# One list by time for both layers, skip terms on ScalarE, and a fifth state weighed by GpSimd

## What was changed

Three things are done together.

- The tasks of both layers go into one list by time, and the meeting of all engines between the layers is gone. Layer 1's buffers are laid out again so that those of sequence 0's preparation do not overlap what the tail of layer 0 still uses; the weights of layer 1 are loaded in two parts. The fetch of sequence 0 and its norm wait only for the buffers of the last halves of layer 0, its transposes and projections for the last gate of the scan.
- The skip term (`xm * D`, two blocks for each pair) is computed by ScalarE, as a Copy with a scale of one value per partition.
- GpSimd weighs five states in sixteen, 0, 3, 6, 9 and 12, where it weighed four.

Besides, the scheduler now models TensorE's pace, the second outer product of the MLP is made by two matmuls of 256 columns in place of eight of 64, and the places of the dense work in layer 1 move a little (`LAG`, `SPANS`).

```diff
-POOL_STATES = (0, 4, 8, 12)
+POOL_STATES = (0, 3, 6, 9, 12)
...
-                    add("g", ("skip", q, d), 1.56, tick - 4, ("a", "silu_x", j) if j else None, only(j, ("g", "du", j, e)),
+                    add("a", ("skip", q, d), 0.66, tick - 4, ("a", "silu_x", j) if j else None,
...
-LAG = 4
-SPANS = {"early": (-40, -26), "late": (-28, 4), "second": (-4, 20), "mlp": (10, 80), "close": (8, 16)}
+LAG = 3
+SPANS = {"early": (-46, -22), "late": (-24, 8), "second": (-4, 20), "mlp": (14, 86), "close": (8, 28)}
...
+def at_pace(used, start, length, share):
+
+    now = start
+    while length > 1e-9:
+        window = int(now / WINDOW)
+        pace = 0.5 if window and used.get(window - 1, 0.0) < LOW * WINDOW else 1.0
+        part = max(1e-9, min((window + 1) * WINDOW - now, length / pace))
+        used[window] = used.get(window, 0.0) + part * share
+        length -= part * pace
+        now += part
+    return now
...
+LAYER1_FROM = 1140
+
+
+def all_tasks():
+
+    tasks, late = layer0_tasks(), layer1_tasks()
+    last, scanned = NH - 1, ("v", "gate", NH * ND - 1)
+    rows_read = [("v", "gate", ND * last - 1), ("a", "yt", last - 1, MI - 1), ("a", "res", last, TC - 1),
+                 ("a", "dl", last, MI - 1), ("s", "rows", last)]
+    late["s", "early"] = (0.6, -60, rows_read, 8.0)
+    late["s", "weights"] = (0.6, -40, [("v", "o", last, TC - 1)], 10.0)
...
+    more = {("s", "fetch", 0): rows_read, ("g", "clear", 0): [scanned], ("g", "clear", 5): [("s", "keep", B - 1)],
+            ("a", "split", 0): [("g", "clear", 0)], ("p", "xt", 0, 0, 0): [scanned],
+            ("p", "qk", 0, 0, 0): [("s", "early")], ("p", "pa", 0, 0): [("s", "early")],
+            ("a", "pa", 0, 0): [("a", "m", last, KD - 1)], ("p", "pb", 0, 0): [("v", "zeros")],
+            ("s", "stack", 0): [("g", "clear", 3)], ("v", "sm", 0, 0, 0): [("a", "later"), ("g", "clear", 1)],
+            ("p", "pv", 0, 1, 0): [("g", "clear", 4)], ("v", "square", 0, 0): [("v", "o", last, TC - 1)],
+            ("s", "resid", 0): [("s", "keep", B - 1)], ("v", "e1", 0, 0): [("s", "weights")],
+            ("v", "pa", 1, 0): [("g", "clear", 5)], ("v", "pb", 1, 0): [("s", "keep", B - 1)]}
+    for name, (length, tick, after, wait) in late.items():
+        mine = [a[:1] + ("L1",) + a[1:] if a in late and a not in rows_read else a for a in after + more.get(name, [])
+                if a in late or a in tasks]
+        tasks[name[:1] + ("L1",) + name[1:]] = (length, tick + LAYER1_FROM, mine, wait)
+    return tasks
...
-            sp.wait_ge(piece_added, piece_of(NH, 0, 0, 0))
-            sp.wait_ge(held_added, pool_group(NH, 0, 0))
-            sp.dma_start(w_l1[:, :], w_in[:, L0_COLS:W_COLS]).then_inc(weights1_in, 16)
-            sp.wait_ge(x_kept, 16 * B)
-            end_round(sp, 1, leader=True)
...
+                elif kind == "skip":
+                    j, e, d = task[1] // ND, task[1] % ND, task[2]
+                    piece, m = piece_of(j, e, 0, d), e * MD + d
+                    act.wait_ge(xm_silu, j + 1)
+                    if piece >= W_SLOTS:
+                        act.wait_ge(piece_added, piece - W_SLOTS + 1)
+                    f(heavy[:, piece % W_SLOTS, :], xm[j % 2][:, m, :], ACT.Copy, scale=param("dskip")[:, m:m + 1])\
+                        .then_inc(skip_done, 1)
...
-                    G.tensor_scalar(heavy[:, piece % W_SLOTS, :], xm[j % 2][:, m, :], param("dskip")[:, m:m + 1],
-                                    None, ALU.mult).then_inc(skip_done, 1)
...
-            end_round(pe, 1)
-            pe.wait_ge(weights1_in, 16)
-            pe.wait_ge(setup1_a, 1)
-            pe.wait_ge(setup1_v, 3)
-            pe.wait_ge(setup1_p, 1)
...
-                    for m in range(MF):
-                        last = mm(bank[:, m * 64:(m + 1) * 64], rows[part, 4, m % 2 * P:(m % 2 + 1) * P],
-                                  rows[part, 2, m // 2::4], start=True, stop=True, skip_group_check=True)
+                    for e in range(2):
+                        last = mm(bank[:, e * D:(e + 1) * D], rows[part, 4, e * P:(e + 1) * P], rows[part, 2, :],
+                                  start=True, stop=True, skip_group_check=True)
...
+            for task in PE_ORDER:
+                if task[0] != "L1":
+                    scan_task(task)
+                elif task[1] in ("sm", "mt", "st", "pv", "ot"):
+                    attend(task[1:])
+                else:
+                    dense(task[1:])
+            end_round(pe)
```

More of the change, by code:

```diff
@@ L294, in layer0_tasks @@
         empties = {
-            "cv": lambda: [("g", "skip", ND * (j - 1) - 1, MD - 1)],
+            "cv": lambda: [("a", "skip", ND * (j - 1) - 1, MD - 1), ("g", "du", j - 2, ND - 1)],
             "xd": lambda: [("s", "rows", j - 1)],
@@ L557, in layer1_tasks, with by_time @@
     return tasks
-def by_time(tasks, pools, pool_of):
+WINDOW, LOW = 3.413, 0.45
+SHARES = {"sm": 0.5, "st": 0.5, "ms": 0.15, "e1": 0.03, "e2": 0.03, "mt": 0.25, "dl": 0.5}
+def at_pace(used, start, length, share):
[8 more added lines that the diff above has]
+    return now
+def by_time(tasks, pools, pool_of, opens):
     missing, followers, ready, empties, needs = {}, {name: [] for name in tasks}, {}, {}, {}
     for name in tasks:
-        if name[0] == "p" and name[1] in pool_of:
+        if name[0] == "p" and pool_of(name[1:]):
             empties[name[1:]] = [who for who in "av" if (who,) + name[1:] in tasks]
@@ L575, in by_time @@
             followers[a].append(name)
-    open_tasks = {e: {n for n in tasks if n[0] == e and not missing[n]} for e in "pavgs"}
+    open_tasks = {e: {n: None for n in tasks if n[0] == e and not missing[n]} for e in "pavgs"}
     free, orders, banks, held = {e: 0.0 for e in "pavgs"}, {e: [] for e in "pavgs"}, {}, {}
+    used = {}
     for _ in tasks:
@@ L583, in by_time @@
                 if name in needs:
-                    start = max(start, min(at for at, _ in pools[pool_of[name[1]]]))
+                    start = max(start, min(at for at, _ in pools[pool_of(name[1:])]))
                 choice = (start, tasks[name][1], name)
@@ L590, in by_time @@
         end, e, unit = start + length, name[0], name[1:]
-        open_tasks[e].discard(name)
+        if e == "p":
+            end = at_pace(used, start, length, SHARES.get(unit[1] if unit[0] == "L1" else unit[0], 1.0))
+        del open_tasks[e][name]
         free[e] = end
@@ L601, in by_time @@
                 held.pop(unit)[0] = end + 0.06
+        for pool in opens.get(name, ()):
+            pool[0] = end + 0.06
         for one in followers[name]:
@@ L606, in by_time @@
             if not missing[one]:
-                open_tasks[one[0]].add(one)
+                open_tasks[one[0]][one] = None
     return orders, banks, max(free.values())
[L611 to L632, removed]
+LAYER1_FROM = 1140
[6 more added lines that the diff above has]
+    late["s", "weights"] = (0.6, -40, [("v", "o", last, TC - 1)], 10.0)
+    late["v", "zeros"] = (0.6, -50, rows_read, 0.06)
+    late["a", "later"] = (0.35, -50, [scanned], 0.06)
+    for i, length in enumerate((1.2, 0.45, 2.7, 2.7, 0.7, 0.7)):
+        late["g", "clear", i] = (length, -50 + i, [("g", "clear", i - 1)] if i else [], 0.06)
+    more = {("s", "fetch", 0): rows_read, ("g", "clear", 0): [scanned], ("g", "clear", 5): [("s", "keep", B - 1)],
[11 more added lines that the diff above has]
+    return tasks
@@ new lines, with pool_of @@
+SIDE_POOL = [[0.0, [bank]] for bank in SIDE_BANKS]
+WIDE_POOL = [[float("inf"), banks] for banks in WIDE_BANKS]
+DENSE_POOL = [[float("inf"), banks] for banks in DENSE_BANKS]
+def pool_of(unit):
+    if unit[0] != "L1":
+        return "side" if unit[0] in LENGTH0 else None
+    return "wide" if unit[1] in ("sm", "st", "ot") else "dense" if unit[1] in LENGTH or unit[1] == "mt" else None
+ORDERS, BANKS, END = by_time(
+    all_tasks(), {"side": SIDE_POOL, "wide": WIDE_POOL, "dense": DENSE_POOL}, pool_of,
+    {("v", "gate", NH * ND - 1): DENSE_POOL + WIDE_POOL[:1], ("v", "var", B - 1): WIDE_POOL[1:]})
@@ L634, in layer0_units, with bank_units @@
+PE_ORDER, ACT_ORDER, DVE_ORDER, POOL_ORDER, SP_ORDER = [ORDERS[e] for e in "pavgs"]
+def bank_units():
     out, side, turn = [], 0, 0
@@ L679, in build @@
         ident = param("ident")
-        L0_COLS = W_AT["qk"][0]
-        b_wide, c_wide, drive, heavy, after_scan = place(
+        L0_COLS, MLP1_AT = W_AT["qk"][0], W_AT["g1"][0]
+        b_wide, c_wide, drive, heavy, xm1_at = place(
             arena_at, ("b_wide", [P, B_SLOTS, HALF]), ("c_wide", [P, C_SLOTS, HALF]),
             ("drive", [P, DRIVE_SLOTS, MD, HALF]), ("heavy", [P, W_SLOTS, HALF]))
[L686 to L692, removed]
@@ new lines, in build @@
+        (h0, neg_a, ew_sum, ln_stats, ln_mv, ln_rstd, ln_shift, row_stats, row_mv, row_q, carry, tail, mix, x_row0, _) = place(
+            h0_at, ("h0", [P, MF, HALF]), ("neg_a", [P, MI * NS]), ("ew_sum", [P, NT]), ("ln_stats", [P, NT, 6]),
```

(68 more changed lines are left out.)

218 lines of the change are left out of this document (120 added, 98 removed).

## The program it belongs to

```python
# layer 0, per sequence: selective scan, its MLP, a norm over the whole sequence; plus an expert MLP
xm, res = split(x @ in_proj.T); xm = silu(conv(xm))          # 512 channels
delta, Bm, Cm = softplus(dt @ W), ...                        # 16 states
h = exp(delta * A) * h + delta * Bm * xm                     # per token, channel and state
y = sum over the 16 states of (h * Cm) + xm * D              # xm * D is the skip term
m = (y * silu(res)) @ out_proj.T
c = m + gelu(m @ ffn_w1.T + b1) @ ffn_w2.T + b2
x = x + (c - mean(c)) / sqrt(var(c) + eps) + expert_mlp(xn)
# layer 1, per sequence: causal attention with 16 heads of 16, a memory gate, an MLP
x = x + (softmax(causal q k.T) @ v + gated * mem_val) @ out_w + out_b
      + gelu(xn @ W1.T + s * xn @ m1.T + b1) @ (W2 + s * m2).T + b2   # m1, m2: outer products of 16 rows of xn
```

## Where the time went without the edit

| what | us |
|---|---|
| median of 3 runs (lowest, highest) | 4395.09 (4394.37, 4398.85) |
| the profiled execution, its own time | 4399.27 |
| span of the profiled execution | 4397.6 |
| TensorE busy, granted clock over the span | 3975.8 (90%), 0.942 |
| VectorE busy | 3209.4 (73%) |
| ScalarE busy | 2545.6 (58%) |
| GpSimd busy | 2218.5 (50%) |
| last scan of layer 0 ends about | 2055 |
| layer 1's first fetch of a sequence begins about | 2137 |
| TensorE busy in the 600 us from 2400 to 3000 (inside layer 1) | 565.0 |

### Its profile

One profiled execution on the slowest core, in us unless ns is written; L12 is line 12 of the kernel. 1 busy time (PEld: TensorE's weight loads), 2 busy tenths in 40 slices (PEclk: granted clock), 3 DMA queues, 4 the chain that ended last, 5 costly groups with the idle time before them and its releaser, 6 DMA issues.

```text
span 4397.6 us, 61104 instructions
## 1 busy us (share of the span) xinstructions
PE 3975.8 (90%) x19424; PEld 2311.6 (53%) x19424; DVE 3209.4 (73%) x6124; ACT 2545.6 (58%) x3918; POOL 2218.5 (50%) x1738
## 2 busy tenths in 40 slices
PE   7988898999999999997589899999999999999997
PEld 4555655656555555565344454454454544544543
DVE  0399999999999999997374756848567485775743
ACT  3387778677777778764135445545545455455444
POOL 0399999898989999995211312213121131321311
PEclk9989899999999999998779989999998999999998
DMA  2244544444445555543311211212112111221210
GB/s 104 81 154 151 162 146 163 152 163 155 159 152 162 154 159 161 158 149 106 117 43 52 59 52 59 74 52 69 43 59 81 52 62 50 59 74 52 66 28 25
DMA packets 249890, 442.04 MB, mean 101 GB/s; under 512 B 25748, under 2 KB 80356, under 8 KB 248932
## 3 DMA queue, kind: packets, MB, share of 16 engines
q1 hardware_dynamic: 249572, 438.14, 32.1%
HBM read 366.39 MB, written 69.21 MB: 99 GB/s over the span
## 4 chain that ended last, share of the span: by engine, by line
PE 60%; DVE 16%; issue 10%; ACT 6%; POOL 5%; DMA 2%; SPq 0%; DVEq 0%; POOLq 0%; ACTq 0%
PE ps L1262 6%; PE ps L1364 6%; PE ps L1357 6%; PE ps L1225 5%; DVE ps L1716 5%; PE ps L1244 4%; POOL drive L1947 3%; PE ps L1174 3%; PE ps L1287 3%; PE ps L1293 2%; DVE heavy L1694 2%; DVE ps L1752 2%; DVE held L1716 2%; PE ps L1099 2%; PE ps L1134 2%
## 5 line engine op out<-in xcount | busy, mean ns | idle before, releaser
L1947 POOL TENSOR_TENSOR drive<-du,b_wide 128x1024 f32<-128x1024 f32 x512 | 1204.2, 2370 | 183.5 <-DVE held L1716 77.9
L1379 ACT ACTIVATE exps<-ps 128x1024 f32<-128x1024 f32 (+3 forms) x768 | 621.0, 810 | 611.5 <-PE ps L1244 581.0
L1980 POOL TENSOR_SCALAR_AFFINE_SELECT exps<-exps 128x256 f32<-128x256 f32 x512 | 209.2, 411 | 1357.7 <-ACT exps L1379 1356.3
L1379 ACT ACTIVATE ps<-delta,neg_a 128x512 f32<-128x512 f32 x1024 | 683.9, 686 | 152.6 <-DVE heavy L1694 135.4
L1752 DVE CUSTOM_DVE_ANT_0 ps<-ps,later 128x128 f32<-128x128 f32 (+3 forms) x1024 | 484.6, 512 | 260.9 <-PE ps L1225 255.0
L1174 PE MATMUL ps<-p_all,heavy 128*128 128x128 f32 x3328 | 490.5, 284 | 103.3 <-DVE heavy L1694 95.4
L1174 PEld LDWEIGHTS ps<-p_all,heavy 128*128 128x128 f32 x3328 | 403.1, 146 | 301.6 <-DVE heavy L1694 163.7
L1694 DVE TENSOR_TENSOR heavy<-c_wide,ps 128x512 f32<-128x512 f32 x768 | 512.5, 671 | 0.5
L1716 DVE TENSOR_TENSOR_SCAN ps<-ps,carry,drive 128x512 f32<-128x512 f32 x384 | 484.3, 1275 | 26.3 <-ACT ps L1379 26.0
L1716 DVE TENSOR_TENSOR_SCAN ps<-ps,drive 128x512 f32<-128x512 f32 x384 | 460.5, 1216 | 38.4 <-ACT ps L1379 33.0
L1225 PE MATMUL ps<-ks,qs 64*128 64x512 f32 (+3 forms) x1536 | 338.0, 437 | 92.1 <-DVE smax L1752 49.3
(11 more groups left out here) (180 smaller groups left out, 6447.4 us busy)
## 6 DMA issues: line engine op xcount, KB each, us to landing
b_wide<-bc_dram SPq DMA_DIRECT2D x512, 256.0 KB, 3.4
c_wide<-bc_dram SPq DMA_DIRECT2D x512, 256.0 KB, 3.6
stacks<-parts SPq DMA_DIRECT2D x192, 256.0 KB, 2.4
qs<-stacks SPq DMA_DIRECT2D x128, 192.0 KB
ks<-stacks SPq DMA_DIRECT2D x128, 192.0 KB, 4.2
x_row<-in_x SPq DMA_DIRECT2D x15, 1024.0 KB, 7.8
resid<-mix SPq DMA_DIRECT2D x9, 1024.0 KB, 5.1
x_row<-resid SPq DMA_DIRECT2D x9, 1024.0 KB, 5.6
```

The lines of the kernel that those rows point to most:

```text
L1379: return nc.scalar.activation(out_, in_, func, **kw)
L1947: G.tensor_tensor(drive[:, g % DRIVE_SLOTS, :, :], du[:, e, :, :], wide(b_wide[:, g % B_SLOTS, :], MD), ALU.mult).then_inc(driven, 1)
```

## Timing with the edit

Run time went down by 2.7%.

The changed kernel took 4273.95 us (median of 4 runs, 4271.84 to 4281.71), the kernel before beside it 4394.73 us (median of 4, 4390.94 to 4398.85). The ratio is 0.9728 with a 95% interval of 0.9711 to 0.9745: 121 us faster, where 84 were forecast. The profiled execution took 4272.54 us.

What follows compares the result with a forecast made beforehand. VectorE was taken to pace the scan, TensorE and GpSimd close behind, and only order to set the seam. From 4395 us, 26 for the scan and 58 for the seam gave 4311 us, range 4280 to 4345.

Steps and rivals of the forecast that it cites:

- Layer 1, forecast as zero give or take 10 us: Inside layer 1: new places and its other orders were counted as zero, give or take 10 us.
- The scan, forecast as 26 us: Layer 0's scan: VectorE sheds 43 us of weighing; 60% counted, 26 us, as in-order waits grow with engines level.
- ScalarE, feared as the road to a slower kernel: Scan: two more ScalarE tasks a pair ahead of its decays help make VectorE wait 1.5 us more per pair than saved.
- The seam, forecast as 58 us: Between the layers: norm and fetch move ahead of the scan's end, projections mix with layer 0's tail; 58 us less.
- 53 us: Seam, 2100 to 2260 us: TensorE's 100.7 us of work, packed as densely as later, need 107 us, 53 less.
- The forecast's way to a slower kernel: VectorE waits in the scan and 8 us in each of layer 1's 8 sequences eat the seam: 4410 us; slower 0.03.

## Review

### Why the prediction was wrong: layer 1 counted as zero, an undersized scan, and a seam sized too high

The kernel went from 4394.73 to 4273.95 us, 121 us; 4311 us was forecast, with a range of 4280 to 4345. The direction held, the size did not. The main cause of the measured outcome is the work inside layer 1: with its edits alone (new places, the scheduler's pace model, a cheaper outer product) the kernel took 4355.7 us, 39 us less than before, and 80 us less than the kernel before with the same fixed order of ties. Then come the scan's edits, 43 us on that same base, and the one list for both layers, 32 us.

By experiments the gain adds up so: the ordered ties cost 41 us, the scan's edits give 43, layer 1's edits 80, both together 7 more than their sum, and the one list 32: 121 us. Each of these differences is uncertain by about 10 us, an estimate from the intervals of the two ratios. The landmarks of the two traces divide it otherwise: the scan ends 35.3 us sooner, from there to layer 1's first exponential it is 62.8 us less (181.5 to 118.7), and from there to the end 28.7 less. They hide that edits with opposite signs fall into one interval.

**Layer 1, forecast as zero give or take 10 us: the step that failed.** Its edits were worth 39 us against the kernel before, and its orders moved the time by tens of us in either direction.
- One part could be priced ahead. The change makes the MLP's second outer product with two matmuls of 256 columns in place of eight of 64. Those cost 37.5 us in the trace before and 17.2 us after; with the old form put back alone in the changed kernel, all orders kept, it took 4298.3 us, 24 us more. The forecast put this edit at nothing and gave no reason.
- The rest is the order of the work. The list scheduler of before broke ties by a Python set's arbitrary order. With a fixed order in its place, and not one operation changed, the kernel before took 4436.0 us, with the opposite fixed order 4437.4 us: 41 and 43 us more than with the order that before happened to have. From the first of these the new places in layer 1 alone gave 28 us (4408.2), the scheduler's pace model alone 51 us (4384.6), places and outer product 92 us (4343.9), all of layer 1's edits 80 us (4355.7). So the change gave up an order worth 41 us and then won about 80. That other orders of the same operations are worth tens of us is shown, since places and pace model change nothing else. That the pace model as such makes better lists is not shown: each edit drew one list, and a good draw would look the same.
- The link between list and time is TensorE's clock, as the traces show it. Behind the first exponential the same 10837 matmuls took TensorE 2019.4 us at a granted clock of 0.94 in the kernel before and 2067.2 us at 0.90 with the ordered ties; 275 against 423 us of that stretch were at 1.2 GHz, 65 us of it in one piece near the end. With all of layer 1's edits it was 234 us, at a clock of 0.95. Why one list holds the clock better than another stays open.
- The landmark's 28.7 us are the sum of these. In the profiled executions the stretch from the first exponential to the end is 2167 us before, 2208 with ordered ties, 2126 with all edits but the one list, and 2138 in the changed kernel.

**The scan, forecast as 26 us: right mechanism, undersized.** The forecast took 60% of the 43 us that VectorE no longer spends on weighing, and left the rest to growing waits. With the scan's edits alone (against the kernel with ordered ties) the time fell by 43 us, from 4436.0 to 4393.1, uncertain by about 10. The waits hardly grew: VectorE's idle time ahead of all its scans went from 82.6 to 86.0 us. It moved, as less of it was spent ahead of the scans that wait for ScalarE (64.7 to 42.9 us) and more ahead of those for GpSimd's states (17.9 to 43.1). ScalarE, feared as the road to a slower kernel, was no limit. TensorE didn't become one either: it was busy for 1838.8 us in the scan before and 1823.4 after, at clocks of 0.96 and 0.97. In the two main traces the scan ends only 35.3 us sooner, because the ordered ties made it 9 us longer first.

**The seam, forecast as 58 us: right by the landmark, too high by the experiment.** 62.8 us less lie between the last scan and the first exponential. But with every other edit made and the meeting of the engines and the two separate lists kept the kernel took 4306.2 us, so the one list, with the new order of layer 1 that it brings, is worth 32 us. Of the 62.8 us, 13.8 come with the other edits (181.5 to 167.7 us with the meeting kept) and 49.0 with the one list, which gives back 11.6 behind the first exponential, where 54 more matmuls now lie, and 2.6 in the scan. The overlap itself is as forecast: the wait of layer 1's first transposes fell from 37.9 to 5.5 us. What failed is its size, as work that the landmark sees as gone has moved past it. That the landmark comes near 58 us is luck in part: the forecast worked out 53 us, said that some of it stays, and named no terms that bring it to 58.

**The sum.** Scan and one list together gave 75 us by experiment where 84 were forecast, so two errors, 17 too low and 26 too high, nearly cancelled. Layer 1's 39 us and the 7 us of the parts together made the miss of 37 us. The time lies 6 us below the range; with the old outer product put back it was 4298.3 us, inside it. The forecast's way to a slower kernel was also added up wrongly: 48 us more in the scan, 64 more in layer 1 and 58 less at the seam make 4449 us, not 4410.

### What to carry to other kernels

Where a change replaces the order of the work by a scheduler's new output, measure the old kernel with the new tie-breaking first: here a reordering without any changed operation cost 41 us, about as much as the scan's edits gained, and an edit judged against the lucky old list (4393 against 4395 us) seemed worth nothing when it was worth 43 us. Price every edit in a diff by its rows, also the small one that comes along: 256 short matmuls were 37.5 us. After moving work across a landmark, count the instructions on both sides of it before calling a shorter interval a gain. When idle time ahead of one group of instructions falls, look at the neighbouring groups before calling it gone.

### What was not expected of the hardware

- Matmuls of 3 rows by 64 columns cost far more than their share of columns. Eight of them took 1.08 us at the full clock and 1.74 us at 1.2 GHz; two of 256 columns, with the same results, took 0.50 and 0.79 us. In all, the 256 short ones took 37.5 us before, and the 64 long ones 17.2 after.
- TensorE's clock fell to 1.2 GHz and stayed there with the engine busy nearly all the time: 10.21 of 10.5 us at 0.50. The fall came just behind two groups of matmuls of 16 columns. The Trainium skill, "TensorE: Matmul & The Clock Gate", section "HAM oscillation — how this bites in real kernels", gives the rule as no idle gaps; this stretch had hardly any, so idle time isn't all that goes with a fall. What brings it about is open: in another order of the same kernel groups of 16 columns passed without a fall, and matmuls of 64 columns came only after it; with the 64-column form put back in the changed kernel the median moved by little more than these matmuls' own time.
- The executions of one program spread with the clock: of the kernel with the scan part alone the two fastest of ten, 4377.95 and 4378.94 us, had 0.941 and 0.940, the other eight, 4389 us and more, 0.932 to 0.935.
